# Constant stack rows in SBUF, and one compact inversion of the softmax sums

### What is the reference?

```python
x = x + 0.5 * ffn(layernorm(x))      # 8 routed experts (top 2) + 2 shared, hidden 64
x = x + attention(layernorm(x))
x = x + 0.5 * ffn(layernorm(x))

# attention
q, k, v = split(x @ w_qkv); q, k = rotate(q, cos, sin), rotate(k, cos, sin)
attn = softmax(where(causal, q @ k.T / sqrt(8), -inf))
return (attn @ v) @ w_o
```

### Which lines change?

The eight constant rows of each head's 32 are no longer in the DRAM stacks. GpSimd sets both stack tiles once in SBUF (q to 0, k to 1), and each load brings only the 24 data rows of each of four heads: eight transfers for a pair of stacks, where there were two. The row of maxima has a DRAM array `m_d` of its own, zeroed at the start by four stores in place of eight larger ones, and loaded by one more transfer in each round. The softmax sums, one row for each head, go to `l_d` as they are; once per batch they are read back as a 128 x 128 tile, inverted, and stored to `li_d`, from which stage C loads each head's row to eight partitions. The reciprocals of 128 x 1024 in each round, and four pieces of 128 x 256 in the first two tiles of stage C, are gone.

```diff
-        l_d = nc.dram_tensor("l_d", [BATCH, P, SEQ], F32)
+        l_d = nc.dram_tensor("l_d", [BATCH, HEADS, SEQ], F32)
+        li_d = nc.dram_tensor("li_d", [BATCH, HEADS, SEQ], F32)
+        m_d = nc.dram_tensor("m_d", [BATCH, SETS, 4, SEQ], F32)
...
-            count = (b + 1) * (128 * SETS)
-            eng.wait_ge(o_out, count)
+            eng.wait_ge(o_out, (b + 1) * (80 * SETS))
+            eng.wait_ge(li_out, (b + 1) * 16)
...
-            eng.dma_start(lc[:, :], l_d[b, :, p * TILE:(p + 1) * TILE]).then_inc(o_in, 16)
+            eng.dma_start(lc[:, :], li_d[b, :, p * TILE:(p + 1) * TILE].unsqueeze(1)
+                          .to_broadcast([HEADS, DH, TILE])).then_inc(o_in, 16)
...
             for b in range(BATCH):
-                for stack, row in ((qs_d, mrow), (ks_d, ones)):
-                    sp.dma_start(stacked(stack, b, 3).rearrange("h d (a q) -> h d a q", q=P),
-                                 row[:, :].unsqueeze(1).to_broadcast([P, KB, P])).then_inc(zero_rows_out, 16)
+                sp.dma_start(m_d[b].rearrange("s g (a q) -> (s g a) q", q=P), mrow[:, :]).then_inc(zero_rows_out, 16)
...
-                sp.dma_start(qst[:, p, :].bitcast(F32), qs_d[b, s]).then_inc(done, 16)
-                sp.dma_start(kst[:, p, :].bitcast(F32), ks_d[b, s]).then_inc(done, 16)
+                for stack, src in ((qst, qs_d), (kst, ks_d)):
+                    for g in range(4):
+                        sp.dma_start(stack[32 * g:32 * g + 24, p, :].bitcast(F32),
+                                     src[b, s, 32 * g:32 * g + 24, :]).then_inc(done, 16)
+
+            def maxima_in(b, s, p, done):
+                sp.dma_start(qst[24:P:32, p, :].bitcast(F32), m_d[b, s]).then_inc(done, 16)
...
-                sp.wait_ge(zero_rows_out, 32 * BATCH)
+                sp.wait_ge(zero_rows_out, 16 * BATCH)
+                sp.wait_ge(stacks_clear, 2)
                 for p in range(2):
                     stack_in(0, p, p, att_in[p])
+                    maxima_in(0, p, p, att_in[p])
...
-            def inverses_out(b, s, n):
-                count = n + 1
-                sp.wait_ge(l_inv, count)
-                for g in range(4):
-                    sp.dma_start(l_d[b, 32 * s + 8 * g:32 * s + 8 * g + 8, :],
-                                 inv[32 * g + 8:32 * g + 16, :]).then_inc(o_out, 16)
+                sp.dma_start(l_d[b, 4 * s:4 * s + 4, :], oT[DH:P:32, :]).then_inc(o_out, 16)
+
+            def sums_in(b):
+
+                sp.wait_ge(o_out, (b + 1) * (80 * SETS))
+                sp.dma_start(sums, l_d[b].rearrange("h (a q) -> (h a) q", q=P)).then_inc(l_in, 16)
+
+            def inverses_out(b):
+                sp.wait_ge(l_inv, b + 1)
+                sp.dma_start(li_d[b].rearrange("h (a q) -> (h a) q", q=P), inv).then_inc(li_out, 16)
...
                 if there(0) and not there(-1):
                     projection_weights_low()
+
+                    pool.memset(qst[:, :, :].bitcast(F32), 0.0).then_inc(stacks_clear, 1)
+                    pool.memset(kst[:, :, :].bitcast(F32), 1.0).then_inc(stacks_clear, 1)
...
-            def invert(n):
-
-                positive(n)
-                dve.reciprocal(inv, inv).then_inc(l_inv, 1)
-
-            def positive(n):
-
-                dve.wait_ge(o_copied, 2 * n + 4)
-                dve.tensor_scalar(inv, oT, TINY, None, ALU.max).then_inc(l_step, 1)
-                dve.wait_ge(l_step, n + 1)
+            def invert(b):
+
+                dve.wait_ge(l_in, (b + 1) * 16)
+                if counted(b):
+                    dve.wait_ge(li_out, b * 16)
+                dve.tensor_scalar(sums, sums, TINY, None, ALU.max).then_inc(l_step, 1)
+                dve.wait_ge(l_step, b + 1)
+                dve.reciprocal(inv, sums).then_inc(l_inv, 1)
+
+            for n in range(ROUNDS - 1):
+                copy_out(n)
+                if n % SETS == 0 and n > 0:
+                    invert(n // SETS - 1)
...
-                if there(0) and not there(-2):
-                    reciprocals(2 * t)
...
-                if there(0) and not there(-2):
-                    reciprocals(2 * t + 1)
+                if there(0) and not there(-1):
+                    invert(BATCH - 1)
```

More of the change, by code:

```diff
@@ L63 @@
 TOP = 5
+STACK_IN = 16 * 9
 CHUNKS_OF = [
@@ L184, in macaron @@
         pr = sb("pr", [P, PROBS, SEQ])
-        oT, inv = half[:, 0].rearrange("p a b -> p (a b)"), half[:, 1].rearrange("p a b -> p (a b)")
+        oT = half[:, 0].rearrange("p a b -> p (a b)")
+        sums, inv = half[:, 1, 0, 0:P], half[:, 1, 0, P:2 * P]
         ffn = pr[:, :, :].rearrange("p a b -> p (a b)").rearrange("p (n t) -> p n t", t=TILE)
@@ L190, in macaron @@
         hg = ffn[:, 3 * ROUTED:3 * ROUTED + CHUNKS, :]
-        mrow, ones = sb("mrow", [P, P]), sb("ones", [P, P])
+        mrow = sb("mrow", [P, P])
         mrT = sb("mrT", [32, P], F32R)
@@ L218, in macaron @@
         theta_ready, sines_ready = sem("theta_ready"), sem("sines_ready")
-        zero_rows_ready, zero_rows_out = sem("zero_rows_ready"), sem("zero_rows_out")
+        zero_rows_ready, zero_rows_out, stacks_clear = sem("zero_rows_ready"), sem("zero_rows_out"), sem("stacks_clear")
         router_clear, v_clear = sem("router_clear"), sem("v_clear")
@@ L258, in macaron @@
         o_copied = sem("o_copied")
-        l_step, l_inv, o_out = sem("l_step"), sem("l_inv"), sem("o_out")
+        l_in, l_step, l_inv, li_out, o_out = sem("l_in"), sem("l_step"), sem("l_inv"), sem("li_out"), sem("o_out")
         probs_free = sem("probs_free")
@@ L396, in _ @@
                 for p in range(2):
-                    sp.wait_ge(att_in[p], 32)
+                    sp.wait_ge(att_in[p], STACK_IN)
                 for kind in range(2):
@@ L405, in _ @@
                         for g in range(4):
-                            sp.dma_start(qs_d[b, s, 32 * g + 24, :].rearrange("(t q) -> t q", q=P),
+                            sp.dma_start(m_d[b, s, g, :].rearrange("(t q) -> t q", q=P),
                                          mrT[8 * g:8 * g + 8, :].bitcast(F32)).then_inc(m_out, 16)
@@ L413, in _ @@
                     stack_in(0, p, p, m_in)
+                    maxima_in(0, p, p, m_in)
             for kind in range(2):
@@ L422, in round_in @@
                 stack_in(b, s, s % 2, att_in[s % 2])
+                maxima_in(b, s, s % 2, att_in[s % 2])
                 count = round_done(n)
@@ L447, in _ @@
                     sums_out(b, s, n)
-                    inverses_out(b, s, n)
+                    if s == 0 and b > 0:
+                        inverses_out(b - 1)
+                    if s == SETS - 1:
+                        sums_in(b)
             for s in range(SETS):
@@ L458, in _ @@
                     sums_out(BATCH - 1, s, n)
-                    inverses_out(BATCH - 1, s, n)
+                    if s == 0:
+                        inverses_out(BATCH - 2)
             def store(t):
@@ L471, in step_c @@
                 if there(-1) and not there(-2):
-                    inverses_out(BATCH - 1, SETS - 1, ROUNDS - 1)
+                    inverses_out(BATCH - 1)
             sums_out(BATCH - 1, SETS - 1, ROUNDS - 1)
+            sums_in(BATCH - 1)
             tile_steps(step_c)
@@ L514, in later_constants @@
                 pool.memset(vst[:, :, :, :, DH:32], 1.0).then_inc(v_clear, 1)
-                pool.memset(ones[:, :], 1.0)
                 pool.memset(mrow[:, :], 0.0).then_inc(zero_rows_ready, 1)
@@ L1146, in copy_out @@
                 if counted(n):
-                    dve.wait_ge(o_out, n * 128)
+                    dve.wait_ge(o_out, n * 80)
                 dve.tensor_copy(oT[:, 0:TILE], psO[:, 0, :]).then_inc(o_copied, 1)
@@ L1370, in _ @@
                 with pe.Fori(0, ROUNDS) as n:
-                    pe.wait_ge(m_in, n * 32 + 32)
+                    pe.wait_ge(m_in, n * 128 + 128)
                     for i in range(32):
@@ L1384, in _ @@
                     pe.transpose(ps[:, 4, 0:P], mrow[:, :], ident[:, :]).then_inc(m_T, 1)
-                pe.wait_ge(m_in, ROUNDS * 32 + 64)
+                pe.wait_ge(m_in, ROUNDS * 128 + 2 * STACK_IN)
             def attention(t, dst):
@@ L1444, in round_of @@
                         if k == ATT_TILES:
-                            pe.wait_ge(att_in[1 - p], (i + p) * 32 + 32)
+                            pe.wait_ge(att_in[1 - p], (i + p) * STACK_IN + STACK_IN)
                         scores(base + k, k, 1 - p, k - ATT_TILES)
@@ L1448, in round_of @@
                         values(base, n, p, SUMMED_AFTER[k])
-            pe.wait_ge(att_in[0], 32)
+            pe.wait_ge(att_in[0], STACK_IN)
             for k in range(AHEAD):
```

### What did one profiled run look like?

One profiled execution on the slowest core, in us unless ns is written; L12 is line 12 of the kernel. 1 busy time (PEld: TensorE's weight loads), 2 busy tenths in 40 slices (PEclk: granted clock), 3 DMA queues, 4 the chain that ended last, 5 costly groups with the idle time before them and its releaser, 6 DMA issues.

```text
span 612.1 us, 10838 instructions
## 1 busy us (share of the span) xinstructions
PE 536.4 (88%) x3890; PEld 329.1 (54%) x3890; DVE 346.8 (57%) x733; ACT 405.0 (66%) x619; POOL 296.4 (48%) x452
## 2 busy tenths in 40 slices
PE   2548999988974799999999999999998688899895
PEld 2337888777863233333333333333334477777784
DVE  5708888876746034445555555544445756466552
ACT  3406456536233899999999999999997433433321
POOL 6227687976764343333433333444434255455543
PEclk9959999999997599999999999999999889899999
DMA  8933376857669433333333333333422434344443
GB/s 221 274 69 72 77 224 192 221 150 210 196 202 366 166 112 120 104 99 120 121 117 89 97 112 117 119 121 121 122 52 48 108 93 120 92 118 114 103 102 71
DMA packets 50695, 81.94 MB, mean 134 GB/s; under 512 B 7504, under 2 KB 22224, under 8 KB 50640
## 3 DMA queue, kind: packets, MB, share of 16 engines
q1 hardware_dynamic: 48912, 78.09, 45.3%
q10 hardware_dynamic: 1728, 3.15, 1.6%
HBM read 49.50 MB, written 31.72 MB: 133 GB/s over the span
## 4 chain that ended last, share of the span: by engine, by line
PE 49%; DMA 19%; POOL 12%; issue 10%; SPq 5%; ACT 2%; DVE 2%; ACTq 0%; POOLq 0%; DVEq 0%
PE ps L1423 23%; PE ps L1404 19%; DMA pr<-g_d 10%; POOL pr L570 5%; DMA g_d<-gT 5%; PE ps L1278 4%; SPq L325 3%; POOL rl L603 2%; POOL rot L594 2%; DMA qs_d<-rh 2%; DMA ks_d<-rl 1%; SPq L337 1%; PE ps L1227 1%; PE ps L1231 1%; PE ps L1226 1%
## 5 line engine op out<-in xcount | busy, mean ns | idle before, releaser
L850 ACT ACTIVATE pr<-ps 128x1024 f32<-128x1024 f32 x288 | 264.4, 1532 | 1.7 <-PE ps L1404 1.6
L676 POOL TENSOR_SCALAR_AFFINE_SELECT pr<-pr 128x256 f32<-128x256 f32 (+1 forms) x224 | 98.6, 458 | 161.2 <-ACT pr L850 154.2
L1423 PE MATMUL ps<-pr,vv 128*32 128x512 f32 (+3 forms) x1536 | 154.9, 499 | 1.4 <-POOL pr L676 1.4
L1404 PE MATMUL ps<-qst,kst 32*128 32x512 f32 (+2 forms) x768 | 131.0, 428 | 3.8 <-issue 2.5
L1404 PEld LDWEIGHTS ps<-qst,kst 32*128 32x128 f32 x768 | 64.2, 186 | 121.9 <-ACT pr L850 88.8
L1278 PE MATMUL ps<-w,pr 128*128 128x128 f32 x640 | 86.4, 284 | 41.6 <-POOL pr L570 41.6
L748 ACT ACTIVATE tu<-ps 128x512 f32<-128x512 f32 x80 | 47.4, 592 | 94.9 <-PE ps L1231 94.2
L1278 PEld LDWEIGHTS ps<-w,pr 128*128 128x128 f32 x640 | 81.3, 197 | 51.2 <-issue 27.0
L570 POOL TENSOR_TENSOR pr<-pr 128x512 f32<-128x512 f32 x64 | 82.4, 1302 | 50.9 <-issue 26.5
L957 DVE SCALAR_TENSOR_TENSOR pr<-tu,ps 128x512 f32<-128x512 f32 x80 | 54.8, 685 | 79.8 <-ACT tu L748 79.6
L1155 DVE RECIPROCAL half<-half 128x1024 f32<-128x1024 f32 x15 | 98.3, 6554 | 0.5
(11 more groups left out here) (131 smaller groups left out, 630.0 us busy)
## 6 DMA issues: line engine op xcount, KB each, us to landing
pr<-g_d SPq DMA_DIRECT2D x32, 512.0 KB, 6.6
v_d<-vst SPq DMA_DIRECT2D x32, 256.0 KB, 3.3
qst<-qs_d SPq DMA_DIRECT2D x16, 512.0 KB, 3.5
kst<-ks_d SPq DMA_DIRECT2D x16, 512.0 KB, 4.4
vv<-v_d SPq DMA_DIRECT2D x16, 512.0 KB, 3.3
qs_d<-rh SPq DMA_DIRECT2D x16, 256.0 KB, 3.7
ks_d<-rh SPq DMA_DIRECT2D x16, 256.0 KB, 3.7
qs_d<-mrow SPq DMA_DIRECT2D x4, 512.0 KB, 6.7
```

The source lines that it names most:

```text
L676: ins = pool.affine_select(out=blocks, in_=blocks, compare_op=ALU.is_ge, fill=0.0, base=0, pattern=[[0, blocks.shape[1]], [1, P]], channel ...
L850: act.activation(pr[:, k % PROBS, :], psS[k % RING], ACT.Exp, scale=SCALE).then_inc(exp_done, 1)
L1404: ins = pe.matmul(psS[k % RING][:, h * TILE + at:h * TILE + at + n], kst[rows, p, kb * P:(kb + 1) * P], qst[rows, p, q:q + n], start=True, ...
L1423: ins = pe.matmul(psO[32 * g:32 * g + 32, h, q - h * TILE:q - h * TILE + w], vv[:, p, kb, g, :], pr[:, (2 * c + g // 2) % PROBS, x:x + w], ...
```

### What were the times without the change?

| what | before |
|---|---|
| median of three runs | 615.16 us |
| the profiled execution, its own time | 614.16 us |
| span of its trace | 612.1 us |
| PE busy | 536.4 us (88%) |
| ACT busy | 405.0 us (66%) |
| DVE busy | 346.8 us (57%) |
| POOL busy | 296.4 us (48%) |
| DMA traffic | 81.94 MB |
| exponentials, ACT L850, 288 of them | 264.4 us busy, idle before them 1.7 us |
| reciprocals of a round, DVE L1155, 15 of them | 98.3 us busy, 6554 ns each |
| mean granted TensorE clock | 0.958 of full |

### What did the forecast say?

Attention was taken as bound by ScalarE's exponentials, with the late first gates on the path. 8.6 + 1.5 - 1 - 1.5 = 7.6 us off 615.2 gave 607.6; less cold TensorE made it 606.5 us, range 600 to 614.

### What happened to the run time?

Faster: a run takes 0.58% less time than it did.

The changed kernel takes 611.14 us (median of 20 runs, 606.43 to 614.5), the kernel before 614.17 us (20 runs, 610.81 to 620.0). The ratio is 0.9942, with a 95% interval of 0.9923 to 0.9961: about 3.6 us faster (0.0058 x 614.17). It was timed again later beside another variant and gave 0.9908 (0.9871 to 0.9945), about 5.7 us. The forecast was 606.5 us within 600 to 614. The median lies in the range, but the gain is 3.6 us where 8.7 us was forecast. The forecast was counted from the median of three runs of the kernel before, 615.16 us, which 20 runs put at 614.17.

What follows compares the result with a forecast made beforehand.

Steps and rivals of the forecast that it cites:

- The start: Start of first stage: four small stores replacing eight constant-row stores bring tile 0's gates back 8.6 us earlier.
- The end of the first stage: SyncE issues 20 loads instead of six, moving tile-6 stores back about 5 us; only 1.5 us counted as lost.
- The memsets: First stage: GpSimd's two stack memsets take 3.7 us, mostly while waiting for the next gates; 1 us counted as lost.
- Attention: Attention is bound by ScalarE's exponentials; VectorE's full-width reciprocals and store waits and the extra loads run beside them, worth nothing.
- Stage C and the clock: After attention, four fewer VectorE reciprocal pieces gain perhaps 1.5 us; less cold TensorE at the start, about one more.
- The sum: Whole kernel: 8.6 + 1.5 - 1 - 1.5 = 7.6 us faster, plus about one for less cold TensorE.

### Why was the prediction right or wrong?

**The start: right.** The prediction said that the first gates were held back by SyncE, which was still issuing eight constant-row stores, and that the change would bring them forward by 8.6 us and that this would last. The gates landed 9.8 us earlier (20.87 us for 30.69): the store went out 6.6 us earlier, near the 7.1 forecast, and landed 3.2 us faster where 1.5 was forecast, and the loads at the end of the first stage were issued 7.6 us earlier in one trace of the changed kernel and 10.2 in another. With the eight stores put back at the start the kernel took 1.0102 of the time before, 10 to 12 us more than as changed. The early gates are the cause of the measured gain. That kernel's gates landed 10.9 us later than as changed. Its first stack load went out another 2.5 us later than that in one comparison of traces (187.27 us for 173.88), and TensorE's granted clock between 50 and 60 us was 0.71 there and 1.00 as changed.

**The end of the first stage: right in kind, wrong in size.** This is the step that failed most. The prediction saw that SyncE would issue 20 loads in place of six, 5 us more (it was 5.7, as a load of 24 rows took SyncE 0.4 us, no less than one of 128 rows), and then took only 1.5 us for it, because the stores behind them "already queue behind loads in flight" and a quarter of the stack bytes is gone. Measured from the first of these loads to the first exponential, the kernel before takes 21.36 us and the changed one 24.48 and 25.21: 3.1 to 3.9 us. Two runs show that the issues are what counts. In the kernel before, with the same bytes in 12 more issues, it was 24.03 us, and the time was 0.52% longer (0.23 to 0.81). In the changed kernel with six whole loads again it was 21.30 us, and the kernel took 0.982 of the time before. Before the change the last stores of tile 6 did queue behind loads, but that did not hide the longer row of issues: the first of these stores went out 8.9 us after the first load where it had been 3.1, and only the last store's landing, 4.99 us for 8.11, gave a part back (5.7 us more of issue, at most 3.9 lost).

The Trainium skill, page "DMA: Bandwidth & Descriptors", section "Rules for kernel authors", says of two transfers to disjoint halves of the partitions that they run on the same engines and that one transfer of 128 partitions is to be used. The runs agree that one transfer is the cheaper way, with 2.7 us lost by splitting four loads into 16; that the pieces share engines no run here shows. The same page, section "Why a DMA increments its semaphore by 16 and not by 1", says that a copy is spread over the largest number of engines, up to 16, that divides the outermost size on both of its sides. An estimate by that rule: 24 rows go to 12 engines, two rows each, as many as 32 rows over 16, so that the quarter of bytes saved would have relieved none of those 12. No run here shows single engines.

**The memsets: a cost that did not show.** One microsecond was counted for GpSimd's two memsets. They took 1.8 us each, near the 3.7 us estimated, and stood on the chain of waits. Moved into idle time they made no difference that could be measured (0.9904 and 0.9908 of before, each known to 0.4%). In the traces TensorE got its work 1.3 us sooner that way, had stood idle for 3.31 us, and lost the gain again at the lower clock level.

**Attention: right that it is untouched.** VectorE's 98.3 us of reciprocals ran beside ScalarE's exponentials. With that part of the change alone the kernel took 0.9986 of the time before (0.9949 to 1.0022). From the first exponential to the last three it was 263.26 us before and 263.67 to 263.82 after, so about half a microsecond was lost.

**Stage C and the clock: two gains that did not come.** The prediction gave 1.5 us to the four reciprocal pieces that left the first tiles of stage C, and about 1 us to a TensorE less cold at the start. From GpSimd's first gated product to the store of the next tile's gates it took 7.0 to 7.7 us in three kernels with the old start and no memsets, and 6.8 to 7.5 us in four traces with the new: a few tenths at most, and behind that the lead did not grow. From the last three exponentials to the end it took 145.96 us before, and 146.22, 153.09 and 143.97 in three traces of changed kernels. In the kernel before with the sums' part alone it took 145.01. Whatever the pieces cost is smaller than this scatter, which follows the granted clock (0.91 in the stage of 153.09 us, 0.98 in that of 143.97). The first tiles show no gain either: ScalarE has the gates of the third tile 46.23 us after the last exponentials in the kernel before and 44.43 in the kernel before with split loads, and 45.07 to 50.27 in the six traces without the pieces.

**The sum.** Forecast: 8.6 + 1.5 - 1 - 1.5 + 1, some 8.6 us, of which 1.5 is stage C and the last 1 the colder clock. Found: 7.6 to 10.2 before the last loads, less 3.1 to 3.9 behind them, less 0.5 in attention, and nothing that can be told in stage C. That leaves 4.5 us at the first exponential in one trace of the changed kernel and 6.3 in the other, and 3.6 and 5.7 us were timed. What was missing against the forecast is, by size, the 1.6 to 2.4 us too little for the 20 issues, the 1.5 of stage C, the 1 of the clock and the 0.5 of attention. Why the lead of the gates shrank from 9.8 to 7.6 us along the first stage in one trace and kept 10.2 in the other stays open.

### What carries over to other kernels?

An engine that issues transfers in program order is a resource like the others. At both ends of the first stage the time hung on what stood in SyncE's queue ahead of a store that other engines waited for: eight large stores replaced by four small ones at the start gave a lead of 8 to 10 us, 14 more issues at the end took 3 to 4 back. So when rows of a tile are left out of a load, count the issues that the gap costs (four for one here, at 0.4 us each for 24 rows as for 128), and put them where nothing urgent stands behind. And work taken from an engine that is not the bottleneck brought nothing that could be measured: a third of VectorE's busy time went, and with that part alone the kernel took 0.9986 of the time before (0.9949 to 1.0022). A piece of work on the chain of waits need not be worth its length either: the memsets were moved away, TensorE got its work sooner, and its clock, lower after the wait, took the gain back.

### What did the runs show that was not expected?

The last stage differs by up to 9 us between executions of nearly the same program, and its length goes with TensorE's granted clock. These are the stretches of two traces, the changed kernel again and the one with its memsets early, whose last exponentials start within 0.2 us of each other (columns: stretch, length, busy time and number of instructions of PE, PEld, DVE, ACT and POOL, granted clock, DMA share, GB/s). The changed kernel again:
```profile
490.00:510.00 20.00, 17.15 (x103) 14.72 (x101) 9.26 (x35) 6.59 (x15) 10.03 (x11) 0.91 0.41 98
...
550.00:570.00 20.00, 18.07 (x106) 15.18 (x104) 10.55 (x41) 6.80 (x16) 8.80 (x9) 0.91 0.50 120
```
With the memsets early:
```profile
490.00:510.00 20.00, 18.48 (x119) 15.73 (x118) 12.74 (x38) 9.08 (x21) 10.06 (x10) 1.00 0.50 124
...
550.00:570.00 20.00, 17.91 (x117) 15.59 (x116) 9.36 (x34) 7.56 (x18) 12.03 (x14) 1.00 0.37 95
```
At 0.91 TensorE starts 103 and 106 matmuls in 20 us, at 1.00 it starts 119 and 117. A fall comes behind a wait of TensorE for GpSimd. In the first trace of the changed kernel:
```profile
566.93 1.54 PE L1286 MATMUL ps<-w,pr 128*128 128x128 f32 x8 [1.95 <-POOL pr L591]
...
568.12 0.77 PE L1234 MATMUL ps<-xh,w1h 128*128 128x512 f32 x1
568.69 0.63 PE L1235 MATMUL ps<-xh,w1l 128*128 128x512 f32 x1
```
After 1.95 us without work a matmul of 512 columns takes 0.63 us, at the lower level of 1.2 GHz, where it took 0.39 before; but after a wait of 1.68 us earlier in the same trace it kept the upper level of 2.4 GHz, and with the memsets early even after one of 2.09 us. In the second trace of the changed kernel five waits of 1.93 to 2.85 us for gated products ended at the lower level, with the memsets early one of 2.64 us. So the length of a wait alone does not tell here which level follows. Stage C, with such waits in many of its tiles, is where these traces differ most, and a single trace says little about a microsecond there.
